# Multi-query attention in float32: how the softmax shifts get from the maxima to the query rows

## Chip, cores and metric

One core of one Trainium2 chip runs the whole program. The metric is the device time of one execution in microseconds (us).

## The reference, cut to what matters

A block of three parts works on x of 2 x 2048 tokens with 512 channels, all in float32: half a mixture-of-experts layer, an attention layer, and the same half layer again. The change is in the attention.

```python
x = x + 0.5 * ffn(layernorm(x))
q = (y @ Wq + bq)      # y = layernorm(x); 16 heads of 32 channels
k, v = y @ Wk + bk, y @ Wv + bv      # one head of keys and values for all queries
scores = einsum("bhsd,btd->bhst", q, k) / sqrt(32)
out = einsum("bhst,btd->bhsd", softmax(scores), v)
x = x + out @ Wo + bo
x = x + 0.5 * ffn(layernorm(x))
```

## The kernel before

The program runs in stages: routing and experts, then `project` (queries, keys, values), then `attention`, then routing, experts and `combine`. Only the end of `project` and `attention` matter here.

**Groups, steps, pairs.** `attention` works through 32 groups G: 8 chunks of 512 queries, times 4 sets of 4 heads. A group has 16 steps of 128 keys. Two steps form a pair p, so a group has 8 pairs, numbered 0 to 7, and `phase(G, p)` of each engine is written for a pair. In a pair TensorE (PE) computes 8 scores blocks (`scores`, L1776: 128 keys by 512 queries, into the 3 banks of `pS`), ScalarE (ACT) takes the exponential of each (`exponential`, L1744, into `prob`), and PE multiplies the probabilities of the pair before with the values (`values`, L1825, into `pO`). GpSimd (POOL) adds probabilities in pairs for the denominators (L1691) and starts a DMA of 1 MB per pair that adds them up (L1707).

**Maxima and shifts.** Softmax needs the maximum of each query's scores beforehand. For that PE computes the scores a second time, turned round (`maxima`, L1797: 128 queries by 512 keys, into the ring `pM` of 4 banks), and VectorE (DVE) reduces each block to one column of `mx` (L1914). A group has 64 such blocks (16 units of 128 queries of one head, 4 blocks each). They are made for the next group between the scores of this one, 8 per pair, one after each scores block. In pairs 6 and 7 they already belong to the group after the next: `AHEAD` is 16. Group 0 makes all 64 blocks of group 1 in its pairs 0 to 5, by `FIRST_BLOCKS` 11 or 10 per pair. Group 0's own maxima are made in `project` (L1298, L1408).

At the end of pair 5 (`SHIFT_PAIR`) DVE's `make_shifts` turns the 64 columns into 16 negated maxima per partition, as a high part that float32r holds and a rest (L1924, L1925, L1928). They lie in `shift`, a tile of 128 x 512 that is zero elsewhere (memset L1976). At the end of pair 6 (`COPY_PAIR`) PE transposes it in four squares of 128 (`transposed_shifts`, L1815) into a bank of the ring `pM`. From there ACT copies two heads (L1749) and DVE two heads (L1935) to rows 96 to 127 of the query tile `qT[g]`, whose rows 0 to 95 hold the queries in three parts. The keys `kT` have ones in rows 96 and 97 and zeros below, so the scores matmul over 128 rows adds the shift of its query: the exponential needs no bias.

**Order and waits.** Each engine's program is written out in this order by hand, and semaphores tie them: a scores block waits until the exponential three blocks before it is done (`s_ex`), a maxima block until its ring bank was reduced (`bank_free`, `s_mr`). The first scores blocks of a group wait for the copies of the shifts. At pair 4 (`SUM_PAIR`) PE sums the denominators of the group before (L1836) and DVE copies them (`copy_d`, L1946); SyncE (SP) sends them through DRAM (L1618, L1620, L1623, L1629). In every fourth group (G = 5, 9, ... 29) pairs 4 to 7 also make an output block (`output`, L1807, added by DVE at L1919).

## Time and profile before

| | us |
|---|---|
| median of 3 runs (lowest, highest) | 3182.35 (3176.6, 3187.31) |
| the profiled execution | 3182.29 |
| its span, from first to last instruction | 3180.6 |
| PE busy in it | 2770.0 |
| POOL busy | 2218.7 |
| DVE busy | 2046.3 |
| ACT busy | 1522.7 |

The span is shown below in stretches of the timeline: each row has a start in us from the span's start, how long the run of instructions took, the engine and the line of code. An engine's row may merge several instructions (x8). What stands in square brackets is how long the engine had been idle before, and whose work released it. Attention lies between about 819 and 2500 us.

### The profile page before, as it was taken

Reading aid. Unit: us, or ns where it says so; the run is one execution under the profiler, and the core shown is the slowest. Engines: PE = TensorE matmul, PEld = TensorE weight load, DVE = VectorE, ACT = ScalarE, POOL = GpSimd, SP = SyncE. Lnnn points to the kernel's source line nnn. Section 1 sums busy time; section 2 is a strip of 40 time slices with the busy share of each in tenths; the row PEclk is TensorE's granted clock in tenths of the full one; section 3 lists DMA queues with packets and bytes.
Section 4 is the critical chain, followed back from the end, with each engine's and each line's share of the span. In section 5 each row is a group of like instructions: output and inputs, shape, how many; then the busy total and the mean of one; then the engine's idle time right before and its main releaser. Section 6 shows DMA issues by size and latency. Waiting matters only on the chain. (4 is left out here: it accounts for less than half of the span.)

```text
span 3180.6 us, 44938 instructions
## 1 busy us (share of the span) xinstructions
PE 2770.0 (87%) x15264; PEld 1651.1 (52%) x15264; DVE 2046.3 (64%) x3922; ACT 1522.7 (48%) x2871; POOL 2218.7 (70%) x1430
## 2 busy tenths in 40 slices
PE   7967777388899999999999999999999776888870
PEld 4644444166455555555555555555554464555540
DVE  7843222267788878788787887887874394333334
ACT  5522222153466656566566665665656351222220
POOL 2248888462489879799798897997978323777770
PEclk9978888689999999999999999999999877999995
DMA  5669999895377777678676776776766364999998
GB/s 211 220 198 244 237 241 242 184 272 189 83 157 161 144 159 147 137 170 160 143 162 134 167 144 139 164 150 155 148 135 140 121 219 135 212 236 240 236 184 322
DMA packets 216987, 575.78 MB, mean 181 GB/s; under 512 B 33980, under 2 KB 35004, under 8 KB 192824
## 3 DMA queue, kind: packets, MB, share of 16 engines
q0 software_dynamic: 87296, 343.98, 53.7%
q1 hardware_dynamic: 125240, 220.55, 21.4%
q10 hardware_dynamic: 4224, 8.39, 0.7%
q8 instruction: 123, 2.02, 0.3%
q14 instruction: 104, 0.85, 0.1%
HBM read 230.94 MB, written 155.24 MB: 121 GB/s over the span
## 5 line engine op out<-in xcount | busy, mean ns | idle before, releaser
L1914 DVE TENSOR_REDUCE attention_mx<-attention_pM 128x1 f32<-128x512 f32 x1984 | 1209.3, 682 | 197.0 <-PE attention_pM L1797 196.3
L1744 ACT ACTIVATE attention_prob<-attention_pS 128x512 f32<-128x512 f32 x2048 | 1032.7, 624 | 592.2 <-PE attention_pS L1776 591.8
L1691 POOL TENSOR_TENSOR attention_pair<-attention_prob 128x1024 f32<-128x1024 f32 x380 | 949.6, 2504 | 210.0 <-ACT attention_prob L1744 199.3
L1776 PE MATMUL attention_pS<-attention_qT,prep_kT 128*128 128x512 f32 x2048 | 840.6, 412 | 3.1 <-ACT attention_prob L1744 2.2
L1797 PE MATMUL attention_pM<-prep_kT,attention_qT 96*128 96x512 f32 x1984 | 788.2, 398 | 1.8 <-DVE attention_mx L1914 1.1
L1776 PEld LDWEIGHTS attention_pS<-attention_qT,prep_kT 128*128 128x128 f32 x2048 | 387.5, 190 | 308.9 <-issue 210.2
L1825 PE MATMUL attention_pO<-attention_prob,attention_v 128*32 128x512 f32 x4096 | 491.7, 598 | 0.0
L768 POOL DMA_INDIRECT sum<-experts_res,c_table x256 | 403.7, 1577 | 125.4 <-issue 79.4
L1797 PEld LDWEIGHTS attention_pM<-prep_kT,attention_qT 96*128 96x128 f32 x1984 | 377.9, 190 | 92.0 <-DVE attention_mx L1914 16.5
L752 POOL DMA_INDIRECT experts_rows<-xn_rows,c_table x256 | 250.7, 979 | 103.8 <-issue 70.1
L797 PE MATMUL experts_pT<-c_ident,experts_rows 128*128 128x128 f32 x1024 | 169.8, 307 | 120.8 <-issue 46.8
L943 DVE TENSOR_SCALAR experts_res<-experts_pD,experts_rows 128x512 f32<-128x512 f32 x128 | 93.5, 749 | 272.8 <-DMA sum<-experts_res,c_table 173.4
L1825 PEld LDWEIGHTS attention_pO<-attention_prob,attention_v 128*32 128x32 f32 x4096 | 110.1, 109 | 252.4 <-issue 155.6
L1691 POOL TENSOR_TENSOR prep_acc<-attention_prob 128x1024 f32<-128x1024 f32 x68 | 165.7, 2449 | 88.6 <-ACT attention_prob L1744 84.1
L797 PEld LDWEIGHTS experts_pT<-c_ident,experts_rows 128*128 128x128 f32 x1024 | 141.0, 209 | 155.8 <-issue 105.4
L922 DVE COPY experts_xT<-experts_pT 128x512 f32<-128x512 f32 x128 | 88.3, 690 | 198.7 <-PE experts_pT L797 133.5
L892 ACT ACTIVATE experts_res<-experts_pD,experts_rows 128x512 f32<-128x512 f32 x128 | 85.3, 686 | 257.6 <-DMA sum<-experts_res,c_table 191.2
L309 POOL TENSOR_TENSOR route_eqp<-route_eq,route_count 128x1536 f32<-128x1536 bf16 (+1 forms) x16 | 48.2, 3012 | 201.7 <-ACT route_count L429 201.7
L1691 POOL TENSOR_TENSOR attention_acc<-attention_prob 128x1024 f32<-128x1024 f32 x64 | 156.7, 2473 | 6.5 <-POOL attention_pair L1691 3.5
L884 ACT ACTIVATE experts_sg<-experts_pU 128x256 f32<-128x256 f32 x80 | 30.7, 384 | 267.8 <-PE experts_pU L814 119.8
L878 ACT ACTIVATE experts_xT<-experts_pT 128x512 f32<-128x512 f32 x128 | 76.5, 597 | 108.4 <-PE experts_pT L797 63.3
L814 PE MATMUL experts_pU<-experts_xT,experts_wup 128*64 128x256 f32 x1024 | 123.2, 395 | 1.0 <-issue 1.0
(181 smaller groups left out, 3135.1 us busy)
## 6 DMA issues: line engine op xcount, KB each, us to landing
prep_acc<-attention_pair POOLq DMA_DIRECT2D x96, 1024.0 KB, 7.6
attention_acc<-attention_pair POOLq DMA_DIRECT2D x90, 1024.0 KB, 7.3
attention_qT<-q_parts SPq DMA_DIRECT2D x96, 256.0 KB
xn_rows<-route_xn SPq DMA_DIRECT2D x16, 1152.0 KB, 6.6
experts_wup<-in_L_ffn_w_up_dram SPq DMA_DIRECT2D x64, 256.0 KB
q_parts<-prep_acc SPq DMA_DIRECT2D x64, 256.0 KB, 4.3
ahead_wup<-in_L_ffn_w_up_dram SPq DMA_DIRECT2D x64, 256.0 KB, 9.0
combine_got<-sum SPq DMA_DIRECT2D x16, 1024.0 KB
```

The lines of the kernel that those rows point to most:

```text
L752: pool.indirect_dma_start(rows[e % RING][:, a * HALVES + h, :], None, xn_d, bass.IndirectOffsetOnAxis(ap=k["table"][:, 2 * e + a, h:h + 1] ...
L768: pool.indirect_dma_start(sums[a], bass.IndirectOffsetOnAxis(ap=k["table"][:, 2 * e + a, h:h + 1], axis=0), res[e % 2][:, a, h, :], None, ...
L797: t = pe.transpose(pT[:, half, o:o + P], rows[e % RING][:, a * HALVES + h, c:C:CK], k["ident"][:, :])
L814: t = pe.matmul(pU[n % 2][a * H:(a + 1) * H, v, :], wts[b][0][:, a, c, v * H:(v + 1) * H], xT[e % 2][:, c, a, :], start=c == 0, stop=c == ...
L922: dve.tensor_copy(xT[e % 2][:, 2:4, a, :], pT[:, 1, :].rearrange("p (c n) -> p c n", c=2)).then_inc(s_cd, 1)
L943: dve.tensor_scalar(res[e % 2][:, 1, h, :], pD[:, h, 1, :], rows[e % RING][:, HALVES + h, C + 2 * e + 1:C + 2 * e + 2], None, ALU.mult).th ...
L1691: pool.tensor_tensor(to[:, part], prob[2 * n % PROBS][:, part], prob[(2 * n + 1) % PROBS][:, part], ALU.add).then_inc(s_pair, 1)
L1744: act.activation(prob[t % PROBS][:, h * QT:(h + 1) * QT], pS[:, at, :], ACT.Exp).then_inc(s_ex, 1)
L1776: pe.matmul(pS[:, n % 3, :], kT[:, key:key + P], qT[g][:, h, :], start=True, stop=True).then_inc(s_sc, 1)
L1797: pe.matmul(pM[:, r % RING, :], qT[g][0:3 * DH, h, t * P:(t + 1) * P], kT[0:3 * DH, key:key + 512], start=True, stop=True).then_inc(s_mp, 1)
L1825: ins = pe.matmul(pO[h * DH:(h + 1) * DH, :], v_sb[:, batch * STEPS + t, :], prob[t % PROBS][:, h * QT:(h + 1) * QT], start=t == 0, stop=t ...
L1914: dve.tensor_reduce(mx[:, unit, part:part + 1], pM[:, r % RING, :], X, ALU.max).then_inc(s_mr, 1)
```

## The change

The shifts take another way to the query tile.

- `shift` shrinks to 128 x 32: two times 16 columns (high part, rest). DVE's `make_shifts` turns it itself, with one transpose that turns each square of 32 x 32 (L1910 of the new kernel), into `turned`. `make_shifts` moves to the end of pair 4, ahead of `copy_d`, and gains waits for its own result and for an older transfer.
- At the end of pair 5 (`PLACE_PAIR`) ACT's queue issues 8 DMAs, each of 16 partitions by 32 elements (2 KB), to rows 96 and 97 of `qT[g]` (L1746 of the new kernel). The first scores block of a group waits for all 8.
- PE's four transposes, the two copies of ACT and the two of DVE, and the bank of the ring that they took are gone, and the memset. The scores matmul reads 98 rows rather than 128.
- 24 blocks of maxima are ahead rather than 16: pairs 5 to 7 work for the group after the next. Group 0 makes the 64 blocks of group 1 in pairs 0 to 4, 13 or 12 per pair, and 24 of group 2 in pairs 5 to 7. Group 30 has none in its pairs 5 to 7, where it had none in pairs 6 and 7.
- The units are numbered with the head outside (`h, t` for `t, h`).

```diff
-                    t, h = unit // HG, unit % HG
+                    h, t = unit // HG, unit % HG
...
-        AHEAD = 2 * HG * 2
-        FIRST_BLOCKS = (11, 11, 11, 11, 10, 10)
+        AHEAD = 2 * HG * 3
+        FIRST_BLOCKS = (13, 13, 13, 13, 12)
...
-        SHIFT_PAIR = 5
-        COPY_PAIR = 6
+        SHIFT_PAIR = 4
+        PLACE_PAIR = 5
...
+        SCORE_ROWS = 3 * DH + 2
...
-        shift = m.sb("shift", [P, HG, HG, DH])
+        shift = m.sb("shift", [P, 2, UNITS])
+        turned = m.sb("turned", [P, 2 * UNITS])
...
-                def copy_shift(G, g, h):
-                    if h == 2:
-                        act.wait_ge(s_x, A + G + 1)
-                    act.activation(qT[g][3 * DH:4 * DH, h, :], pM[h * DH:(h + 1) * DH, shift_at[G] % RING, :], ACT.Copy
-                                   ).then_inc(s_sha, 1)
-
-                for h in (2, 3):
-                    copy_shift(0, 0, h)
+                def place_shift(G):
+                    act.wait_ge(s_turn, A + G + 1)
+                    for a in range(HG):
+                        for r in range(2):
+                            at, to = a * DH + r * UNITS, 3 * DH + r
+                            row = qT[G % GPC][to:to + 1, :, :].rearrange("p h (t n) -> p (h t) n", n=P).bitcast(F32)
+                            act.dma_start(row[:, :, a * DH:(a + 1) * DH], turned[at:at + UNITS, :]
+                                          ).then_inc(s_row[G % 2], 16)
+
+                place_shift(0)
                 for G in range(GROUPS):
                     for t in range(STEPS):
                         for h in range(HG):
                             exponential(G, t, h)
-                        if t == 2 * COPY_PAIR + 1 and G + 1 < GROUPS:
-                            for h in (2, 3):
-                                copy_shift(G + 1, (G + 1) % GPC, h)
+                        if t == 2 * PLACE_PAIR + 1 and G + 1 < GROUPS:
+                            place_shift(G + 1)
...
-                    if t == 0 and h < 2:
-                        pe.wait_ge(s_shd, A + G * 2 + h + 1)
-                    elif t == 0:
-                        pe.wait_ge(s_sha, A + G * 2 + h - 1)
+                    if t == 0 and h == 0:
+                        pe.wait_ge(s_row[G % 2], A + (G // 2 + 1) * 128)
                     key = batch * S + t * P
-                    pe.matmul(pS[:, n % 3, :], kT[:, key:key + P], qT[g][:, h, :], start=True, stop=True
-                              ).then_inc(s_sc, 1)
+                    pe.matmul(pS[:, n % 3, :], kT[0:SCORE_ROWS, key:key + P], qT[g][0:SCORE_ROWS, h, :], start=True,
+                              stop=True).then_inc(s_sc, 1)
...
-                    if old in shift_of:
-                        pe.wait_ge(s_sha, A + (shift_of[old] + 1) * 2)
-                        pe.wait_ge(s_shd, A + (shift_of[old] + 1) * 2)
-                    elif old >= 0:
+                    if old >= 0:
                         pe.wait_ge(s_mr, A + freed[old])
...
-                def transposed_shifts(r, G):
-                    bank_free(r)
-                    pe.wait_ge(s_shift, A + G + 1)
-                    for t in range(HG):
-                        ins = pe.transpose(pM[:, r % RING, t * P:(t + 1) * P],
-                                           shift[:, t, :, :].rearrange("p h d -> p (h d)"), k["ident"][:, :])
-                    ins.then_inc(s_x, 1)
...
-                    if p == COPY_PAIR and G + 1 < GROUPS:
-                        transposed_shifts(r, G + 1)
-                        r += 1
...
                     dve.wait_ge(s_mr, A + done)
+                    if G >= 1:
+                        dve.wait_ge(s_row[(G - 1) % 2], A + ((G - 1) // 2 + 1) * 128)
+                        dve.sem_inc(k["dve_on"], 1)
                     dve.tensor_reduce(whole[:, :], mx[:, :, :], X, ALU.max, negate=True).then_inc(s_mx, 1)
...
+                    dve.tensor_reduce(shift[:, 0, :].bitcast(F32R), mx[:, :, :], X, ALU.max, negate=True).then_inc(s_mx, 1)
                     dve.wait_ge(s_mx, A + (G + 1) * 2)
...
+                    dve.tensor_tensor(shift[:, 1, :].bitcast(F32R), whole[:, :], shift[:, 0, :], ALU.subtract
                                       ).then_inc(s_shift, 1)
-
-                def copy_shift(G, g, h):
-                    if h == 0:
-                        dve.wait_ge(s_x, A + G + 1)
-                    dve.tensor_copy(qT[g][3 * DH:4 * DH, h, :], pM[h * DH:(h + 1) * DH, shift_at[G] % RING, :]
-                                    ).then_inc(s_shd, 1)
+                    dve.wait_ge(s_shift, A + G + 1)
+                    dve.transpose(turned[:, :], shift[:, :, :].rearrange("p r u -> p (r u)")).then_inc(s_turn, 1)
...
-                dve.memset(shift[:, :, :, :], 0.0).then_inc(s_init, 1)
-                dve.wait_ge(s_init, 1)
                 make_shifts(0, 0)
-                for h in range(2):
-                    copy_shift(0, 0, h)
```

The rows that follow are each engine's instructions in the order of the program: line, instruction, output and inputs, shape, and how many in a row. First DVE before the change, in one ordinary group, from its pair 3 on, with the copy of the denominators, `make_shifts` after pair 5, the copies of the shifts after pair 6, and the reciprocal.

```order
L1914 TENSOR_REDUCE attention_mx<-attention_pM 128x1 x32
L1946 COPY attention_d<-attention_pM 128x512
L1914 TENSOR_REDUCE attention_mx<-attention_pM 128x1 x8
L1924 TENSOR_REDUCE attention_whole<-attention_mx 128x16
L1925 TENSOR_REDUCE attention_shift<-attention_mx 128x16
L1928 TENSOR_TENSOR attention_shift<-attention_whole,attention_shift 128x16
L1914 TENSOR_REDUCE attention_mx<-attention_pM 128x1 x8
L1935 CAST attention_qT<-attention_pM 32x512 x2
L1952 RECIPROCAL attention_d_in<-attention_d_in 128x16
```

The same place of the changed kernel:

```order
L1891 TENSOR_REDUCE attention_mx<-attention_pM 128x1 x32
L1904 TENSOR_REDUCE attention_whole<-attention_mx 128x16
L1905 TENSOR_REDUCE attention_shift<-attention_mx 128x16
L1907 TENSOR_TENSOR attention_shift<-attention_whole,attention_shift 128x16
L1910 STREAM_TRANSPOSE attention_turned<-attention_shift 128x32
L1920 COPY attention_d<-attention_pM 128x512
L1891 TENSOR_REDUCE attention_mx<-attention_pM 128x1 x16
L1926 RECIPROCAL attention_d_in<-attention_d_in 128x16
```

The shifts are now made before the denominators are copied, eight maxima earlier, and the two copies after pair 6 are gone.

Next ACT before the change, from the branch into the attention block to group 2: exponentials, and two copies of shifts after each pair 6.

```order
L1732 UNCONDITIONAL_BRANCH
L1749 ACTIVATE attention_qT<-attention_pM 32x512 x2
L1744 ACT_TABLE_LOAD
L1744 ACTIVATE attention_prob<-attention_pS 128x512 x56
L1749 ACTIVATE attention_qT<-attention_pM 32x512 x2
L1744 ACTIVATE attention_prob<-attention_pS 128x512 x64
```

The same of the changed kernel:

```order
L1726 UNCONDITIONAL_BRANCH
L1746 DMA attention_qT<-attention_turned 1x16x32 x8
L1738 ACT_TABLE_LOAD
L1738 ACTIVATE attention_prob<-attention_pS 128x512 x48
L1746 DMA attention_qT<-attention_turned 1x16x32 x8
L1738 ACTIVATE attention_prob<-attention_pS 128x512 x64
```

Eight DMAs now stand in ACT's queue between the exponentials of pair 5 and those of pair 6, where two copies stood between pairs 6 and 7.

Last PE before the change, at the seam of pair 6 and pair 7 of a group: the last blocks of pair 6, the transposes, the values, and the first blocks of pair 7.

```order
L1776 MATMUL attention_pS<-attention_qT,prep_kT 128x512
L1797 MATMUL attention_pM<-prep_kT,attention_qT 128x512
L1815 MATMUL attention_pM<-c_ident,attention_shift 128x128 x4
L1825 MATMUL attention_pO<-attention_prob,attention_v 32x512 x8
L1776 MATMUL attention_pS<-attention_qT,prep_kT 128x512
```

And the changed kernel at such a seam:

```order
L1769 MATMUL attention_pS<-attention_qT,prep_kT 128x512
L1787 MATMUL attention_pM<-prep_kT,attention_qT 128x512
L1807 MATMUL attention_pO<-attention_prob,attention_v 32x512 x8
L1769 MATMUL attention_pS<-attention_qT,prep_kT 128x512
L1787 MATMUL attention_pM<-prep_kT,attention_qT 128x512
```

Four instructions of PE are gone between the maxima and the values; nothing takes their place.

## Rows read from the trace of the kernel before

**Rows 1.** The page, part 1: busy time, share of the span, instructions.

```profile
PE 2770.0 (87%) x15264; PEld 1651.1 (52%) x15264; DVE 2046.3 (64%) x3922; ACT 1522.7 (48%) x2871; POOL 2218.7 (70%) x1430
```

**Rows 2.** Groups by line and shape: busy us, mean ns, idle before, releaser.

```profile
L1744 ACT ACTIVATE attention_prob<-attention_pS 128x512 f32<-128x512 f32 x2048 | 1032.7, 624 | 592.2 <-PE attention_pS L1776 591.8
L1815 PE MATMUL attention_pM<-c_ident,attention_shift 128*128 128x128 f32 x128 | 21.4, 291 | 6.6 <-DVE attention_shift L1928 6.5
```

**Rows 3.** Windows: one ordinary group, busy time and count of each engine.

```profile
916.20:964.90 48.70, 48.70 (x280) 27.93 (x276) 42.53 (x73) 33.38 (x66) 44.32 (x24) 1.00 0.84 174
```

**Rows 4.** Timeline of DVE, pairs 4 to 7 and the next group's pair 0.

```profile
952.45 4.88 DVE L1914 TENSOR_REDUCE attention_mx<-attention_pM 128x1 f32<-128x512 f32 x8 [0.92 <-PE attention_pM L1797]
...
959.96 4.88 DVE L1914 TENSOR_REDUCE attention_mx<-attention_pM 128x1 f32<-128x512 f32 x8 [1.66 <-PE attention_pM L1797]
...
965.75 4.88 DVE L1914 TENSOR_REDUCE attention_mx<-attention_pM 128x1 f32<-128x512 f32 x8 [0.29 <-PE attention_pM L1797]
...
972.37 4.88 DVE L1914 TENSOR_REDUCE attention_mx<-attention_pM 128x1 f32<-128x512 f32 x8
977.96 4.88 DVE L1914 TENSOR_REDUCE attention_mx<-attention_pM 128x1 f32<-128x512 f32 x8 [0.71 <-PE attention_pM L1797]
```

**Rows 5.** Timeline of PE and ACT, pairs 5 to 7 of that group.

```profile
959.72 4.03 ACT L1744 ACTIVATE attention_prob<-attention_pS 128x512 f32<-128x512 f32 x8 [3.48 <-PE attention_pS L1776]
...
962.33 0.19 PEld L1776 LDWEIGHTS attention_pS<-attention_qT,prep_kT 128*128 128x128 f32 x1
...
964.97 0.50 PE L1776 MATMUL attention_pS<-attention_qT,prep_kT 128*128 128x512 f32 x1
...
965.51 4.03 ACT L1744 ACTIVATE attention_prob<-attention_pS 128x512 f32<-128x512 f32 x8 [1.76 <-PE attention_pS L1776]
...
968.89 0.66 PE L1815 MATMUL attention_pM<-c_ident,attention_shift 128*128 128x128 f32 x4
...
971.33 0.50 PE L1776 MATMUL attention_pS<-attention_qT,prep_kT 128*128 128x512 f32 x1
```

**Rows 6.** Timeline of ACT, pair 6 of an output group.

```profile
2373.59 4.03 ACT L1744 ACTIVATE attention_prob<-attention_pS 128x512 f32<-128x512 f32 x8 [5.37 <-PE attention_pS L1776]
```

**Rows 7.** DMA issues: by line ns min/median/max; SP's timeline in that group.

```profile
L1618 SPq DMA_DIRECT2D d_parts<-attention_d x124: 215/253/1056, 909.6 to 2469.0; - x124
...
958.32 1.39 SPq L1618 DMA_DIRECT2D d_parts<-attention_d  x4
...
978.31 3.29 SPq L1629 DMA_DIRECT2D attention_d_rec<-d_parts  x4
...
L1013 ACTq DMA_DIRECT2D out_dram<-combine_got x8: 378/378/430, 3123.2 to 3175.8; - x8
```

**Rows 8.** Timeline of group 0: its start, and two of its pairs.

```profile
819.17 0.48 DVE L1976 MEMSET attention_shift<- 128x512 f32 x1 [3.31 <-DVEq L41]
...
820.07 0.19 DVE L1928 TENSOR_TENSOR attention_shift<-attention_whole,attention_shift 128x16 f32<-128x16 f32 x1
...
822.36 0.76 PE L1776 MATMUL attention_pS<-attention_qT,prep_kT 128*128 128x512 f32 x1 [0.86 <-DVE attention_qT L1935]
...
845.47 6.67 DVE L1914 TENSOR_REDUCE attention_mx<-attention_pM 128x1 f32<-128x512 f32 x11 [0.71 <-PE attention_pM L1797]
...
859.65 6.07 DVE L1914 TENSOR_REDUCE attention_mx<-attention_pM 128x1 f32<-128x512 f32 x10 [0.72 <-PE attention_pM L1797]
```

**Rows 9.** Timeline of ACT in group 31, two pairs without maxima blocks.

```profile
2440.74 4.03 ACT L1744 ACTIVATE attention_prob<-attention_pS 128x512 f32<-128x512 f32 x8 [1.40 <-PE attention_pS L1776]
2446.17 4.03 ACT L1744 ACTIVATE attention_prob<-attention_pS 128x512 f32<-128x512 f32 x8 [1.40 <-PE attention_pS L1776]
```

**Rows 10.** Landing: all transfers of `d_parts` (min/median/max), and its small load (page, part 6).

```profile
DMA to landing us min/median/max: 1.5/5.1/7.7
...
attention_d_in<-d_parts SPq DMA_DIRECT2D x31, 8.0 KB, 1.6
```

More of the change, by code:

```diff
@@ L1515, in attention @@
         s_xs = m.sem("xs")
-        s_init = m.sem("init")
         s_sc = m.sem("sc")
@@ L1537, in attention @@
         s_lon = m.sem("lon")
-        s_x = m.sem("x")
-        s_sha = m.sem("sha")
-        s_shd = m.sem("shd")
+        s_turn = m.sem("turn")
+        s_row = m.sems("row", 2)
         def o_raw(g):
@@ L1557, in output_in @@
             return OUT_PAIRS.index(k) if G % GPC == 1 and G > GPC and k in OUT_PAIRS else None
-        at_bank, at_count, freed, shift_at, outputs_done = {}, {}, [], {}, {}
+        at_bank, at_count, freed, outputs_done = {}, {}, [], {}
         def count_items():
@@ L1569, in count_items @@
                         freed.append(count)
-                    if k == COPY_PAIR and G + 1 < GROUPS:
-                        shift_at[G + 1] = len(freed)
-                        freed.append(None)
                     if output_in(G, k) is not None:
@@ L1580, in count_items @@
             return count
-        shift_at[0] = 0
-        freed.append(None)
         ITEMS_ALL = count_items()
-        shift_of = {n: G for G, n in shift_at.items()}
         END = at_bank[GROUPS - 1, 0]
@@ L1733, in _ @@
             def _(act):
-                begin(act, s_ex, s_sha)
+                begin(act, s_ex, *s_row)
                 def exponential(G, t, h):
@@ L1757, in _ @@
                             exponential(G, t, h)
-                        if t == 2 * COPY_PAIR + 1 and G + 1 < GROUPS:
-                            for h in (2, 3):
-                                copy_shift(G + 1, (G + 1) % GPC, h)
+                        if t == 2 * PLACE_PAIR + 1 and G + 1 < GROUPS:
+                            place_shift(G + 1)
             @block.tensor
             def _(pe):
-                begin(pe, s_sc, s_pv, s_lsum, s_mp, s_x)
+                begin(pe, s_sc, s_pv, s_lsum, s_mp)
                 def scores(G, t, h):
@@ L1790, in maxima @@
                     unit, part = n // BLOCKS, n % BLOCKS
-                    t, h = unit // HG, unit % HG
+                    h, t = unit // HG, unit % HG
                     c, g = divmod(G, GPC)
@@ L1883, in phase @@
                             values(G - 1, STEPS + t)
-                pe.wait_ge(s_init, 1)
-                transposed_shifts(0, 0)
                 for G in range(GROUPS):
@@ L1908, in _ @@
             def _(dve):
-                begin(dve, s_mr, s_mx, s_shift, s_shd, s_dc, s_rec, s_oc, s_lrec, s_lon)
+                begin(dve, s_mr, s_mx, s_shift, s_turn, s_dc, s_rec, s_oc, s_lrec, s_lon)
                 def maxima(r, count, n):
@@ L1923, in make_shifts @@
                     dve.wait_ge(s_mr, A + done)
+                    if G >= 1:
+                        dve.wait_ge(s_row[(G - 1) % 2], A + ((G - 1) // 2 + 1) * 128)
+                        dve.sem_inc(k["dve_on"], 1)
                     dve.tensor_reduce(whole[:, :], mx[:, :, :], X, ALU.max, negate=True).then_inc(s_mx, 1)
-                    dve.tensor_reduce(shift[:, :, :, 0].bitcast(F32R).rearrange("p t h -> p (t h)"), mx[:, :, :], X,
-                                      ALU.max, negate=True).then_inc(s_mx, 1)
+                    dve.tensor_reduce(shift[:, 0, :].bitcast(F32R), mx[:, :, :], X, ALU.max, negate=True).then_inc(s_mx, 1)
                     dve.wait_ge(s_mx, A + (G + 1) * 2)
-                    dve.tensor_tensor(shift[:, :, :, 1].rearrange("p t h -> p (t h)"), whole[:, :],
-                                      shift[:, :, :, 0].rearrange("p t h -> p (t h)"), ALU.subtract
+                    dve.tensor_tensor(shift[:, 1, :].bitcast(F32R), whole[:, :], shift[:, 0, :], ALU.subtract
                                       ).then_inc(s_shift, 1)
-                def copy_shift(G, g, h):
-                    if h == 0:
-                        dve.wait_ge(s_x, A + G + 1)
-                    dve.tensor_copy(qT[g][3 * DH:4 * DH, h, :], pM[h * DH:(h + 1) * DH, shift_at[G] % RING, :]
-                                    ).then_inc(s_shd, 1)
+                    dve.wait_ge(s_shift, A + G + 1)
+                    dve.transpose(turned[:, :], shift[:, :, :].rearrange("p r u -> p (r u)")).then_inc(s_turn, 1)
                 def copy_o(c, g):
@@ L1963, in phase @@
                         make_shifts(G + 1, count)
-                    if p == COPY_PAIR and G + 1 < GROUPS:
-                        for h in range(2):
-                            copy_shift(G + 1, (G + 1) % GPC, h)
-                        r += 1
                     if output_in(G, p) is not None:
@@ L1974, in phase @@
                         reciprocals(G - 1)
-                dve.memset(shift[:, :, :, :], 0.0).then_inc(s_init, 1)
-                dve.wait_ge(s_init, 1)
                 make_shifts(0, 0)
-                for h in range(2):
-                    copy_shift(0, 0, h)
                 for G in range(GROUPS):
```

## Prediction

> **What bounds the kernel now.** I read the page's busy times first [rows 1]: PE is busy for 87% of the span, POOL for 70%. Averages over stages prove little, so the next view is one ordinary group of the attention [rows 3]: 48.70 us, PE busy through all of it at a granted clock of 1.00, POOL busy for 44.32, DVE for 42.53, ACT for 33.38. PE sets the pace of a group. ACT's idle time says the same: 592 us before its exponentials, nearly all put down to PE's scores [rows 2].
>
> The timeline of DVE shows the beat of the pairs, since the first reduction of a pair follows PE's first maxima block [rows 4]. From pair 5 to pair 6 it is 965.75 - 959.96 = 5.79 us. From pair 6 to the next group's pair 0, two pairs, it is 977.96 - 965.75 = 12.21 us, where two plain pairs take 11.58. So the shifts cost 0.63 us per group. PE's own rows show most of it: four transposes of 0.66 us in all stand between maxima and values [rows 5], and pair 6 lasts from 964.97 to 971.33 = 6.36 us, 0.57 more than 5.79. The other 0.06 comes in pair 7.
>
> PE is not alone, however. ACT's 8 exponentials of a pair take 4.03 us, then ACT idles for 1.76 until the next pair's first scores block [rows 5]. Within the pair ACT is close behind PE: the weights of the last scores block load at 962.33 and need the fifth exponential, which is done at about 959.72 + 5 x 4.03/8 = 962.24. PE has 0.09 us to spare. What makes ACT start a pair late comes out at PE, but for 0.09 us.
>
> **The change, part by part.** I work against the profiled execution, 3182.29 us, which is the median of the runs (3182.35) to 0.1 us. A measurement of this kernel can tell about 0.3% (9.5 us) from no change.
>
> *Removed: transposes, copies and their bank.* 31 groups are prepared inside the loop. 30 give back 0.63 us. The last (G = 30, ACT-paced there) gives perhaps 0.5. Sum: -19.4 us. The copies of ACT and DVE themselves were hidden and count for nothing more. POOL has to follow: it is busy 44.32 us in a group that becomes 48.1 long, so 3.8 are left and it can.
>
> *Moved: maxima blocks, 24 ahead.* In group 0 DVE sets the pace: 11 reductions take 6.67 us, 10 take 6.07, and each pair has about 0.71 idle [rows 8], so 0.607 per block. Before, pairs 0 to 5 take 4 x 7.38 + 2 x 6.78 = 43.1 us, pairs 6 and 7 2 x 5.79 (without the shifts' part). Now pairs 0 to 4 take 4 x (7.89 + 0.71) + (7.28 + 0.71) = 42.4 and three pairs 5.79 each. Difference: 42.4 + 17.4 - 43.1 - 11.6 = +5.1 us. In return group 30 has no maxima in pair 5. A pair without them takes 2446.17 - 2440.74 = 5.43 us [rows 9], not 5.79: -0.4. Sum: +4.7 us. The number of maxima blocks is unchanged.
>
> *Added at the start of group 0.* Here nothing covers the new path. The memset's 0.5 us goes, so the rest of the shifts is done at 820.07 + 0.19 - 0.5 = 819.8 [rows 8]. The turn on DVE has no row; it lies between 0.19 (the subtraction on 16 columns, which it resembles) and 0.61 (a reduction of 512). I take 0.3. Eight issues of about 0.29 us (below) end at 822.4. The last transfer lands 1.6 us later if it is as quick as the small load of 8 KB, 5.1 if it is like the median of that traffic [rows 10]; no other transfer runs then but the last of a stage, so 1.6: 824.0 against 822.36 before. The first score there took 0.76 us against 0.50 later [rows 8, 5], so PE starts slowly and might do so for longer. Term: +2 us, bounds +1 and +5.5.
>
> *Added in every group: eight DMA issues on ACT's queue.* This is the disputed term. Issues of 2 KB rows by SP have a median of 0.253 us, and four in a row took 1.39 us [rows 7]: 0.25 to 0.35 each, with gaps. With 0.29, eight take 2.3 us, at 0.35 2.8. ACT is idle for 1.76 there. Besides, a DMA needs only the queue, not the engine: its issue may begin when the last exponential is handed over. Its scores block is ready some 0.3 us before the exponential begins and its own duration is 0.62, so up to 0.75 us more is free. Bounds at 0.29 and 0.35: no lead, 2.8 - 1.76 - 0.09 = 0.95 us per group; full lead, 0. Where it can be felt are 24 of the 31 groups: in the 7 output groups ACT's idle before pair 6 is 5.37 us [rows 6], enough for anything near. So the term is 0 to +23 us. I take 0.1 us a group, +2.4, since DMA traffic will make some issues dearer than the median.
>
> By the Trainium skill (Advanced Engine Details and Errata, "Engine Queue Depths") ScalarE has a queue of 8 instructions before it, so the sequencer can run ahead. By that rule the lead is there in full and the term would be 0, the sum 2.4 us lower. No row of this trace shows it for a DMA on ACT.
>
> *Added on DVE: the turn, and two waits.* They hold up `copy_d` behind them, by some 1 us at the end of pair 4. DVE idles for 1.66 us before its first reduction of pair 5 [rows 4], and SP, which waits for the copy, has time: its chain ends a group later. The wait for the older transfers is long met. Cost 0. DVE loses two copies of pair 6, which were covered too.
>
> *The landing.* The transfers are issued at the end of pair 5 and needed after pairs 6 and 7, 11.6 us later less 2.5 of issuing. The longest landing of that kind of traffic is 7.7 us [rows 10]. Cost 0. The scores over 98 rows rather than 128 cost the same: 512 columns move either way.
>
> **Sum.** -19.4 + 4.7 + 2.0 + 2.4 = -10.3 us. Forecast: **3172.0 us**, 0.3% less.
>
> **Rivals.**
>
> *A. ACT becomes late for pair 6.* This one ends on the slow side. Place: ACT's queue between pairs 5 and 6; who waits is PE's last scores blocks of pair 6, and behind them its values. Price: 24 x (8c - 1.76 - L - 0.09) us, with c the cost of an issue and L the lead. For it: SP's issues grow when the 16 DMA engines are full. Four issues of 64 KB took 3.29 us, 0.82 each, and a single 2 KB issue up to 1.06 [rows 7]; in this group DMA is busy at 84% [rows 3]; the only issues from ACT that the trace has took 0.378 us [rows 7]. Against it: the median. Without stall the sum is -12.7. With L = 0.75 the gain is gone at c = 0.39 and the kernel is 9.5 us slower at c = 0.44 us; without the lead at c = 0.30 and 0.35. At c = 0.378 and no lead it costs 24 x 1.17 = 28 us: 3198. At c = 0.45 with the lead: 24 x 1.0 = +24, 3194.
>
> The Trainium skill speaks for this rival (Perfetto Trace Analysis, "DMA Instruction — HWDGE (DVE, Sync)"): the two issuing sequencers share one descriptor generator and wait for its lock, and the buffers behind it can fill. By that rule ACT's issues would lengthen whenever SP's are under way. The trace shows lengthened issues on SP alone, and here SP issues one DMA near that place.
>
> *B. A middle case of A,* with 0.3 to 0.6 us per group: +7 to +14 on -12.7 gives 3177 to 3184, no change.
>
> *C. The time freed on PE isn't given back.* POOL might set the pace of pairs 5 to 0, where each pair has two additions and a DMA start, or ACT might. Then only the added terms are left: +4.7 + 2 = 3189. Against it: POOL's 3.8 us of slack [rows 3], and ACT waiting for PE.
>
> *D. The change doesn't do what it says:* if the rows arrived after the group's start, PE would wait there. A landing of 12 us rather than 7.7 would be needed; at 1 us over, 31 us dearer.
>
> **How the numbers follow.** The forecast with a stall of at most 0.2 us per group: 0.50. Better than that (no stall, a shorter start), 3165 to 3169: 0.07. B: 0.22. A in full: 0.12. C: 0.07. D: 0.02. The line at -0.3% is 3172.8 us, which my forecast hardly passes; of its 0.50 I count 0.38 beyond it. Faster: 0.38 + 0.07 = 0.45, and 0.02 of B for luck, 0.47. Same: 0.12 + 0.20 + 0.04 of C and D = 0.36. Slower: 0.12 of A and 0.05 of C and D = 0.17. The range must take in the better case, B, C and the lower half of A: 3163 to 3194.
>
> **What would show it.** In the profile after, an ordinary group should last 48.1 us, the pair from pair 6 to 7 5.79. If ACT's row before pair 6's exponentials shows the issues ending more than 0.1 us after PE's first scores block, A or B holds, and pair 6 is longer than 5.79 by as much. The mean of an issue on ACT's queue is to be near 0.29 us; 0.4 or more makes the forecast wrong. DVE's pairs in group 0 with 13 reductions should last 8.6 us. The first scores block of group 0 should start at about 824.0. If groups last 48.7 with PE idle or POOL without gaps, C holds.

## The result, and the profile after

The changed kernel takes **3342.57 us** (median of 4 runs, 3336.64 to 3345.16), the kernel before 3183.4 beside it. The ratio is **1.05**, 95% interval 1.0477 to 1.0523: 159 us slower, where I had forecast 10 us faster. The time lies far outside my range. Rival A, the one on the slow side, is what happened, at a price that none of my bounds for it reached.

First the page of the changed kernel, as [rows 1]: PE is busier by 61 us although it has less to do, while DVE, ACT and POOL are less busy than before.

```profile
PE 2831.1 (85%) x15136; PEld 1673.3 (50%) x15136; DVE 2016.7 (60%) x3889; ACT 1498.2 (45%) x2807; POOL 2216.7 (66%) x1430
```

The start of `make_shifts` marks a group. Two in a row in DVE's timeline show an ordinary group, and the first and last show all 30 intervals.

```profile
868.12 0.22 DVE L1904 TENSOR_REDUCE attention_whole<-attention_mx 128x16 f32<-128x64 f32 x1 [0.18 <-DVE attention_mx L1891]
...
1032.64 0.22 DVE L1904 TENSOR_REDUCE attention_whole<-attention_mx 128x16 f32<-128x64 f32 x1 [0.18 <-DVE attention_mx L1891]
...
1087.20 0.22 DVE L1904 TENSOR_REDUCE attention_whole<-attention_mx 128x16 f32<-128x64 f32 x1 [0.18 <-DVE attention_mx L1891]
...
2572.72 0.22 DVE L1904 TENSOR_REDUCE attention_whole<-attention_mx 128x16 f32<-128x64 f32 x1 [0.18 <-DVE attention_mx L1891]
```

An ordinary group now lasts 54.6 us, not 48.70 [rows 3], and not the 48.1 that I expected.

Where in the group? The timeline of ACT and its queue (ACTq) between pairs 5 and 6 answers it, as [rows 5] did before:

```profile
980.37 3.53 ACT L1738 ACTIVATE attention_prob<-attention_pS 128x512 f32<-128x512 f32 x7 [3.48 <-PE attention_pS L1769]
983.65 0.53 ACTq L1746 DMA_DIRECT2D attention_qT<-attention_turned  x1
983.73 0.66 ACT L1738 ACTIVATE attention_prob<-attention_pS 128x512 f32<-128x512 f32 x1
984.21 5.99 ACTq L1746 DMA_DIRECT2D attention_qT<-attention_turned  x7
990.33 2.08 ACT L1738 ACTIVATE attention_prob<-attention_pS 128x512 f32<-128x512 f32 x4 [5.93 <-issue]
```

The eight issues last from 983.65 to 990.20, 6.55 us, 0.82 each in the mean. ACT's exponentials stop for 5.93 us, where they used to stop for 1.76. But the eight are not alike. Timelines of narrow windows take them one by one: the first costs 0.53 us, the next five 0.61 each, the last two more than twice as much. Here are the sixth to the eighth:

```profile
986.77 0.61 ACTq L1746 DMA_DIRECT2D attention_qT<-attention_turned  x1
987.41 1.39 ACTq L1746 DMA_DIRECT2D attention_qT<-attention_turned  x1
988.83 1.37 ACTq L1746 DMA_DIRECT2D attention_qT<-attention_turned  x1
```

PE's timeline shows what the stop does:

```profile
986.91 0.39 PE L1787 MATMUL attention_pM<-prep_kT,attention_qT 96*128 96x512 f32 x1
990.97 0.80 PE L1769 MATMUL attention_pS<-attention_qT,prep_kT 98*128 98x512 f32 x1 [3.67 <-ACT attention_prob L1738]
991.57 0.63 PE L1787 MATMUL attention_pM<-prep_kT,attention_qT 96*128 96x512 f32 x1
991.99 0.63 PE L1769 MATMUL attention_pS<-attention_qT,prep_kT 98*128 98x512 f32 x1
992.42 0.63 PE L1787 MATMUL attention_pM<-prep_kT,attention_qT 96*128 96x512 f32 x1
```

PE fills its three banks of scores, then stands for 3.67 us. When it goes on, its blocks follow each other every 0.43 us, not every 0.23. The windows of the same stretch (time, then busy time and count of PE, PEld, DVE, ACT, POOL, then the granted clock, the DMA engines' busy share and GB/s) name the reason:

```profile
980.40:986.10 5.70, 5.70 (x33) 3.32 (x32) 4.88 (x8) 4.00 (x8) 3.80 (x3) 1.00 0.84 167
986.10:990.30 4.20, 1.20 (x6) 0.63 (x4) 1.89 (x3) 0.00 (x0) 3.14 (x2) 0.92 0.81 160
990.30:992.50 2.20, 1.53 (x4) 1.24 (x5) 0.27 (x1) 2.08 (x4) 0.00 (x0) 0.50 0.91 180
992.50:996.50 4.00, 4.00 (x16) 2.21 (x18) 3.35 (x6) 2.40 (x4) 2.12 (x1) 0.50 0.02 1
```

After the stand the granted clock is 0.50, the lower of its two levels (1.2 rather than 2.4 GHz). Finer windows put the fall at about 989.7, while PE still stands, and the return at about 996.5. So a group pays twice: once for the issues, once for the clock. Pair 6 starts with PE's scores at 985.62 and pair 7 at 997.84, 12.2 us for 5.79. PE's higher busy time is this slow work.

What makes the last two issues dear? Two more windows, of the second to sixth issue and of the last two, show a difference in the DMA engines' share: 0.30 and 1.19 (it can pass 1, since a transfer's whole time is put at its start).

```profile
984.21:987.38 3.17, 3.09 (x22) 1.32 (x14) 2.25 (x5) 0.19 (x1) 3.17 (x3) 1.00 0.30 57
987.38:990.20 2.82, 0.00 (x0) 0.00 (x0) 0.91 (x2) 0.00 (x0) 1.86 (x1) 0.90 1.19 235
```

POOL has issued the pair's transfer of 1 MB at 986.01, and the last two issues fall into it; SP issues nothing between 986.64 and 996.53. But full DMA engines alone are not enough. The first issue, at 983.65, cost only 0.53 us at a share of 1.32, and at the start of the attention, where the same eight issues run from 819.14 to 824.22 beside the load of Wo, each costs 0.60 or 0.61 us in windows as full:

```profile
820.00:821.00 1.00, 0.00 (x0) 0.00 (x0) 0.00 (x0) 0.00 (x0) 0.00 (x0) 0.50 1.01 387
821.00:822.00 1.00, 0.00 (x0) 0.00 (x0) 0.00 (x0) 0.00 (x0) 0.00 (x0) 0.50 1.06 412
```

No run here settles the cause.

### The profile page after: what moved, and what is told of

Read it like the earlier page. It is cut to its first block and busy times, and to the rows that moved or that the text cites. A ratio compares the mean times of both kernels' runs of the same rounds, so it can differ in the third digit from the quotient of the medians.

```text
span 3334.6 us, 44712 instructions
## 1 busy us (share of the span) xinstructions
PE 2831.1 (85%) x15136; PEld 1673.3 (50%) x15136; DVE 2016.7 (60%) x3889; ACT 1498.2 (45%) x2807; POOL 2216.7 (66%) x1430
## 3 DMA queue, kind: packets, MB, share of 16 engines
q0 software_dynamic: 87296, 343.98, 50.8%
## 5 line engine op out<-in xcount | busy, mean ns | idle before, releaser
L1738 ACT ACTIVATE attention_prob<-attention_pS 128x512 f32<-128x512 f32 x2048 | 1044.4, 621 | 774.0 <-PE attention_pS L1769 623.9
L1769 PE MATMUL attention_pS<-attention_qT,prep_kT 98*128 98x512 f32 x2048 | 872.4, 428 | 112.4 <-ACT attention_prob L1738 99.7
L1787 PE MATMUL attention_pM<-prep_kT,attention_qT 96*128 96x512 f32 x1984 | 814.0, 411 | 3.0 <-DVEq L1922 1.0
L1769 PEld LDWEIGHTS attention_pS<-attention_qT,prep_kT 98*128 98x128 f32 x2048 | 402.3, 197 | 442.8 <-issue 222.9
L1807 PE MATMUL attention_pO<-attention_prob,attention_v 128*32 128x512 f32 x4096 | 507.5, 614 | 0.0
L1787 PEld LDWEIGHTS attention_pM<-prep_kT,attention_qT 96*128 96x128 f32 x1984 | 393.9, 199 | 94.0 <-DVE attention_mx L1891 16.3
L309 POOL TENSOR_TENSOR route_eqp<-route_eq,route_count 128x1536 f32<-128x1536 bf16 (+1 forms) x16 | 48.2, 3011 | 200.9 <-ACT route_count L429 200.9
```

The source lines that it names most:

```text
L1738: act.activation(prob[t % PROBS][:, h * QT:(h + 1) * QT], pS[:, at, :], ACT.Exp).then_inc(s_ex, 1)
L1769: pe.matmul(pS[:, n % 3, :], kT[0:SCORE_ROWS, key:key + P], qT[g][0:SCORE_ROWS, h, :], start=True, stop=True).then_inc(s_sc, 1)
L1787: pe.matmul(pM[:, r % RING, :], qT[g][0:3 * DH, h, t * P:(t + 1) * P], kT[0:3 * DH, key:key + 512], start=True, stop=True).then_inc(s_mp, 1)
L1807: ins = pe.matmul(pO[h * DH:(h + 1) * DH, :], v_sb[:, batch * STEPS + t, :], prob[t % PROBS][:, h * QT:(h + 1) * QT], start=t == 0, stop=t ...
```

## The experiments

The kernel before was measured again beside the experiments: its median is 3177.85 us beside the first set of runs below (no placing, issued by SP, three per gap, 24 ahead), 3177.96 beside the second (through DRAM, five and three, SP behind the stores, both transfers by SP), 3176.65 beside the last (six and two, seven and one, store by SP). Each ratio is taken against the one beside it. I call the theory Q: ACT's queue is held by the issues, PE stands, and its clock falls.

**Do the issues cause it?** The eight DMAs are issued only for groups 0 to 3. Later groups use the rows that these left, so their shifts are not their own.

```diff
-                        if t == 2 * PLACE_PAIR + 1 and G + 1 < GROUPS:
+                        if t == 2 * PLACE_PAIR + 1 and G + 1 < GPC:
...
-                    if t == 0 and h == 0:
+                    if t == 0 and h == 0 and G < GPC:
...
-                    if G >= 1:
+                    if 1 <= G <= GPC:
```

> The changed kernel, but the eight DMAs are issued only for groups 0 to 3; later groups use the rows that these left, so the shifts of groups 4 to 31 are those of earlier groups. Theory Q (ACT's queue is held by the issues, PE stands, and its clock falls afterwards): an ordinary group falls from 54.5 us to 48.1, its pair from pair 6 to 7 from 12.2 to 5.8, granted clock 1.00; three groups still pay 6.4 us. Whole kernel about 3183 - 19.4 + 4.7 + 3.5 + 3 x 6.4 = 3191 us. Rival R (the cost lies in the scores over 98 rows, in the new order of DVE, or in 24 blocks ahead): groups stay at 54 us, kernel 3330 or more.

Measured: 3194.4 us, ratio 1.0047 (1.0031 to 1.0062). Its `make_shifts` in DVE's timeline, once the DMAs have stopped:

```profile
1034.60 0.22 DVE L1904 TENSOR_REDUCE attention_whole<-attention_mx 128x16 f32<-128x64 f32 x1 [0.18 <-DVE attention_mx L1891]
1082.51 0.22 DVE L1904 TENSOR_REDUCE attention_whole<-attention_mx 128x16 f32<-128x64 f32 x1
1130.57 0.22 DVE L1904 TENSOR_REDUCE attention_whole<-attention_mx 128x16 f32<-128x64 f32 x1
```

Groups of 47.9 and 48.1 us. The first three intervals, with DMAs, are 54.3, 58.9 and 54.7. Scores over 98 rows, the new order of DVE and the 24 blocks ahead stay in this kernel, so they don't cost the 6.4 us, and the 0.6 us per group that the transposes took is really given back. Rival C falls with it: POOL follows. I had expected 3191 us.

**Is it ACT, or the transfers?** The same eight DMAs, issued by SP behind the load of the denominators.

```diff
-                            act.dma_start(row[:, :, a * DH:(a + 1) * DH], turned[at:at + UNITS, :]
-                                          ).then_inc(s_row[G % 2], 16)
...
                                  ).then_inc(s_di, 16)
+                    if G + 2 < GROUPS:
+                        place_shift(G + 2)
```

> The same eight DMAs per group, issued by SP after it has issued the load of the denominators (about the start of pair 6), not by ACT. Theory Q: groups of 48.1 us, kernel 3183 - 19.4 + 4.7 + 3.5 = 3172 us, whatever an issue costs on SP. If an issue of this shape is as dear on SP as on ACT (0.5 to 0.6 us without load), the shape makes it dear; if 0.25 to 0.35, ACT's queue does. Rival T (the transfers themselves, their landing or their traffic, cost the time): 3330 us stays, or PE waits for the rows at a group's start.

Measured: 3251.17 us, ratio 1.0232 (1.0216 to 1.0249). My 3172 was wrong, and the row that says why is that of the line's instructions, with who waited for them:

```profile
L1603 SPq DMA_DIRECT2D attention_qT<-attention_turned x256: 502/591/2226, 816.7 to 2498.0; - x128
...
  PE attention_pS L1771: 64.6, 23
DMA to landing us min/median/max: 1.6/4.5/8.0
```

ACT is free, but the eight issues occupy SP for 7.8 us, from the start of pair 6, and PE then waits at the start of a group for rows that have not landed, 23 times (once of them for 12 us at the start of the attention, where no work covers it; the other 22 make 52.5 us). After some of these waits its clock falls too (after 2.61 us at 1683.78, a mean of 0.76 over 14 us). That is my rival D, alive after all in this arrangement. The run also tells what is dear: on SP an issue of this shape has a minimum of 0.502 and a median of 0.591 us, on ACT 0.510 and 0.611. It is the shape of the transfer, not the engine that issues it. SP's 2 KB rows, at 0.253 [rows 7], were the wrong neighbour.

The same on SP, but right behind the stores of the denominators:

```diff
+                    if G + 2 < GROUPS:
+                        place_shift(G + 2)
                     sp.wait_ge(s_do, A + 64 * (G + 1))
...
-                    if G + 2 < GROUPS:
-                        place_shift(G + 2)
```

> As the run with the issues on SP, but SP issues the eight right behind the four stores of the denominators, 5 to 6 us earlier, while it waits for these to land. Theory: what cost the other SP run its time was that the rows landed after the group's start (PE waited up to 4 us for them, 23 times); here they land before. Groups of 48.1 us, kernel 3178 - 18.6 + 4 + 4 + some us in groups 1 and 2 = 3172 us. Rival: SP's own chain (denominators to d_in to DVE's reciprocals in pair 6) becomes 5 to 8 us later and DVE waits for it, 1 us or more per group: 3200.

Measured: 3226.74 us, ratio 1.0144 (1.0125 to 1.0162). The rows are in time now (PE waits once, at the very start), and the rival stated there holds, at a higher price than its 3200. DVE's reciprocals, by line:

```profile
L1928 DVE RECIPROCAL attention_d_in<-attention_d_in x31: 244/253/253, 927.3 to 2514.9; 128x16 f32<-128x16 f32 x31
its engine sat idle before it (us, times) until:
  DMA attention_d_in<-d_parts: 82.0, 24
```

SP's chain of the denominators is late by the eight issues, and DVE waits for it 24 times. Neither of the two places that I tried on SP's queue holds eight such issues for nothing; POOL's queue I did not try.

**How does the cost grow with the number of issues in one gap?** Four runs move DMAs of the eight on ACT's queue to other gaps, by a table in place of `PLACE_PAIR`; here the first, with 2 after pair 4, 3 after pair 5 and 3 after pair 6.

```diff
-        PLACE_PAIR = 5
+        PLACES = {9: (0, 1), 11: (2, 3, 4), 13: (5, 6, 7)}
...
-                        if t == 2 * PLACE_PAIR + 1 and G + 1 < GROUPS:
-                            place_shift(G + 1)
+                        if t in PLACES and G + 1 < GROUPS:
+                            place_shift(G + 1, PLACES[t])
```

> The same eight DMAs on ACT's queue, but 2 after pair 4, 3 after pair 5 and 3 after pair 6. Theory Q: ACT has 1.76 us of idle and 0.65 of lead in each gap; three issues of 0.6 to 0.8 us make 1.8 to 2.4, so a stall of 0 to 0.3 us, twice a group, PE's clock stays at 1.00, kernel 3172 to 3185 us. A rival by which the sum of the issue times counts wherever they stand: as the changed kernel, 3340 us.

> The eight DMAs on ACT's queue, 5 after pair 5 and 3 after pair 6. Theory Q: five issues of 0.6 to 0.8 us are 3.0 to 4.0, against a gap of 1.76 and a lead of 0.65, so PE is held 0.6 to 1.6 us per group (24 groups): 3190 + 14 to 38 us = 3205 to 3230. If PE's clock falls only after an idle time such as the 3.7 us of the changed kernel, it stays at 1.00 here and pair 6 is longer by the stall alone; if 1 us is enough, PE's blocks take 0.43 rather than 0.23 us afterwards and the pair is longer by 3 us or more.

> Six of the eight DMAs after pair 5, two after pair 6. With five PE was held 0.5 us a group and its clock stayed at 1.00, with eight 6.4 us at a clock of 0.50 afterwards. If only the issue times count, six cost 0.6 to 0.8 us more than five: groups of 49.2 to 49.4 us. If the clock falls already, the blocks after the stall take 0.43 us rather than 0.23 and the group is 2 us longer than that: 51.

> Seven after pair 5, one after pair 6. Issue times alone: 1.2 to 1.6 us more than with five, groups of 49.9 to 50.3 us. With a fall of the clock after PE has stood for 2 to 3 us: 52 to 53 us. Together with the runs of five, six and eight this tells the share of the issues from that of the clock, and after how long a stand it fell in this kernel.

| DMAs after pair 5 | kernel, us | ratio (interval) | most frequent ordinary group, us | issues after pair 5 take | PE stands |
|---|---|---|---|---|---|
| 3 (and 2, 3) | 3196.38 | 1.0056 (1.0041 to 1.0072) | 48.2 | 1.79 us | 0 |
| 5 (and 3) | 3191.89 | 1.0037 (1.0023 to 1.005) | 48.6 | 3.09 us | 0.21 us |
| 6 (and 2) | 3213.83, one run | - | 49.3 | 3.73 us | 0.85 us |
| 7 (and 1) | 3296.12, one run | - | 52.2 to 53.8 | 5.13 us | 2.26 us |
| 8, the change | 3342.57 | 1.05 (1.0477 to 1.0523) | 54.5 | 6.55 us | 3.67 us |

From five to six a group grows by 0.7 us, one issue. From six to seven it grows by 3 to 4.5. Of that 1.4 us is the seventh issue, a dear one, and the stand grows by as much. The timelines of PE after the stand show where the rest comes from. With six it goes on at full pace, the next block 0.34 us later and then every 0.24:

```profile
1026.04 0.50 PE L1769 MATMUL attention_pS<-attention_qT,prep_kT 98*128 98x512 f32 x1 [0.85 <-ACT attention_prob L1738]
1026.38 0.40 PE L1787 MATMUL attention_pM<-prep_kT,attention_qT 96*128 96x512 f32 x1
1026.62 0.41 PE L1769 MATMUL attention_pS<-attention_qT,prep_kT 98*128 98x512 f32 x1
```

Its windows show the full clock:

```profile
1026.00:1032.00 6.00, 5.96 (x32) 3.16 (x33) 4.13 (x9) 4.37 (x9) 4.45 (x4) 1.00 0.75 146
```

With seven it starts at full pace and falls to 0.43 per block about 0.8 us later:

```profile
1038.36 0.50 PE L1769 MATMUL attention_pS<-attention_qT,prep_kT 98*128 98x512 f32 x1 [2.26 <-ACT attention_prob L1738]
...
1039.19 0.51 PE L1787 MATMUL attention_pM<-prep_kT,attention_qT 96*128 96x512 f32 x1
1039.50 0.63 PE L1769 MATMUL attention_pS<-attention_qT,prep_kT 98*128 98x512 f32 x1
1039.94 0.63 PE L1787 MATMUL attention_pM<-prep_kT,attention_qT 96*128 96x512 f32 x1
```

and the windows before and behind that point show the granted clock at 1.00 and 0.52:

```profile
1038.30:1039.20 0.90, 0.84 (x4) 0.60 (x4) 0.07 (x1) 0.90 (x4) 0.00 (x0) 1.00 0.79 164
1039.20:1042.60 3.40, 3.40 (x12) 2.02 (x14) 2.91 (x5) 2.77 (x6) 1.55 (x1) 0.52 0.60 117
```

With eight the clock is low from the first block on. So the step from six to seven is made of both: 1.4 us of issue, and 1.5 to 3 us of slow blocks.

The length of the stand alone does not tell whether the clock falls. In the run with six PE stands 0.84 to 0.86 us in sixteen groups and keeps the full clock after each. In six more groups, where an issue was held up, it stands longer. After 1.32, 1.88, 2.22 and 2.52 us the clock fell (a mean of 0.76 to 0.88 over 14 us around them); after 1.78 and 2.44 us it stayed at 1.00.

Two of these runs missed what I had expected. Five and three is faster than my 3205 to 3230: the five issues take 3.09 us in an ordinary group, and PE stands 0.21 us, not 0.6 to 1.6. Three per gap is slower than my 3172 to 3185, and no better than five and three. Most of its groups are shorter, but its first two intervals take 53.1 and 54.6 us, where those of five and three take 47.7 and 50.8. Its first two issues come right after pair 4, where the turned shifts are not ready yet in the first groups: ACT's queue waits for them and ACT stops for 6.36 us (to 872.75 in its timeline).

**24 ahead alone.** The kernel before, with transposes and copies, and only the maxima moved.

```diff
-        AHEAD = 2 * HG * 2
-        FIRST_BLOCKS = (11, 11, 11, 11, 10, 10)
+        AHEAD = 2 * HG * 3
+        FIRST_BLOCKS = (13, 13, 13, 13, 12)
...
-        SHIFT_PAIR = 5
+        SHIFT_PAIR = 4
```

> The kernel before with the maxima 24 blocks ahead (13, 13, 13, 13, 12 in group 0), shifts made after pair 4; transposes and copies stay. My sum: +5.1 us in group 0, -0.4 in group 30: 3188 us, ratio 1.0015. Rival: DVE is not the pace in group 0 and the term is 0; or the pairs of 13 cost more than 8.6 us each.

Measured: 3181.89 us, ratio 1.0012 (1.0003 to 1.0021): +4.0 us beside 3177.85, with 1 to 7 in the interval. Its pairs of 13 start at 836.98 and 845.57, 8.59 us apart:

```profile
836.98 7.87 DVE L1914 TENSOR_REDUCE attention_mx<-attention_pM 128x1 f32<-128x512 f32 x13 [0.71 <-PE attention_pM L1797]
845.57 7.87 DVE L1914 TENSOR_REDUCE attention_mx<-attention_pM 128x1 f32<-128x512 f32 x13 [0.72 <-PE attention_pM L1797]
```

**Fewer issues.** Two transfers in place of eight, both on ACT's queue: the turned tile to DRAM after pair 4, from there to both rows after pair 5.

```diff
+                    act.dma_start(t_d[G % 2, :, :], turned[:, :]).then_inc(s_away, 16)
...
+                    act.wait_ge(s_away, A + 16 * (G + 1))
+                    row = qT[G % GPC][3 * DH:3 * DH + 2, :, :].rearrange("r h (t a n) -> r (h t) a n", a=HG, n=DH)
+                    act.dma_start(row.bitcast(F32), t_d[G % 2, :, :].rearrange("(a r u) n -> r u a n", a=HG, r=2)
+                                  ).then_inc(s_row[G % 2], 16)
```

> The changed kernel with two DMAs per group in place of eight, both on ACT's queue: the turned tile goes to DRAM after pair 4 (one transfer, 128 rows), and from there to rows 96 and 97 after pair 5 (one transfer, 128 pieces of 128 bytes). Theory Q (the number of issues at 0.6 to 0.8 us is what holds ACT): an issue of up to 1.3 us fits a gap of 1.76 plus the lead, so groups of 48.1 us, no fall of PE's clock, kernel 3178 - 18.6 + 4 (24 ahead) + 6 (start, two landings) = 3169 us plus some us in groups 1 and 2. Rival: the issue grows with the number of pieces (8 times as many), 0.6 x 4 or more in one DMA: then the gap after pair 5 is too small and the kernel stays above 3200.

Measured: 3177.06 us, ratio 0.9995 (0.9985 to 1.0005), the same as before, and 5% less than the change; I had expected 3169. The two DMAs by line, and ACT's timeline between pairs 4 and 6:

```profile
L1744 ACTq DMA_DIRECT2D t_parts<-attention_turned x32: 321/321/368, 814.9 to 2417.0; - x32
```

```profile
L1749 ACTq DMA_DIRECT2D attention_qT<-t_parts x32: 617/633/1206, 819.6 to 2421.6; - x32
```

```profile
973.41 0.63 ACTq L1749 DMA_DIRECT2D attention_qT<-t_parts  x1
973.48 0.67 ACT L1740 ACTIVATE attention_prob<-attention_pS 128x512 f32<-128x512 f32 x1
975.91 4.03 ACT L1740 ACTIVATE attention_prob<-attention_pS 128x512 f32<-128x512 f32 x8 [1.76 <-PE attention_pS L1775]
```

ACT's idle before pair 6 is 1.76 us again and PE's scores end it. A load of 128 pieces costs 0.63 us to issue, hardly more than one of 16 pieces: the number of DMAs counts. The 18 us that 31 groups save are spent on the 24 blocks ahead (4), a longer start (8.3 us from `make_shifts` to the first score, for 3.2 before), and groups 0 to 2, whose intervals are 49.6 and 53.1.

**Two transfers and 16 blocks ahead.** To win these 4 us back, the shifts are made after pair 5 again. Once SP issues both transfers, once SP the store and ACT the load after pair 6.

```diff
-        AHEAD = 2 * HG * 3
-        FIRST_BLOCKS = (13, 13, 13, 13, 12)
+        AHEAD = 2 * HG * 2
+        FIRST_BLOCKS = (11, 11, 11, 11, 10, 10)
...
-        SHIFT_PAIR = 4
+        SHIFT_PAIR = 5
```

> Two transfers per group through DRAM, both issued by SP, and the maxima again only 16 blocks ahead with the shifts made after pair 5. Two issues of at most 0.6 us and two landings of 2 to 4 us fit the 11 us between the end of pair 5 and the group's start. Expected: 3178 - 18.6 + 5 (start) = 3165 us, faster than both kernels. Rival: the second transfer lands late (landings up to 8 us were seen) and PE waits at the group's start: 3180 to 3210 us.

> Two transfers through DRAM: SP issues the store after pair 5, ACT the load of the rows after pair 6 (0.63 us, in a gap of 1.76); 16 blocks ahead as before. Groups of 48.1 us; the rows have 7 us to land. Expected 3178 - 18.6 + 5 (start) + 3 = 3168 us, faster than both kernels by 0.3%. Rival: the load lands later than 7 us in some groups, as in the run where SP issued both (5 of 31 waited, up to 4 us): 3178 to 3184.

Measured: 3184.04 us, ratio 1.0013 (1.0004 to 1.0023), and 3184.77 us, 1.0018 (1.0006 to 1.003). Both are slightly slower than the kernel before, near the times of the rivals stated there. Most ordinary groups last 48.1 us, but five intervals of the first kernel and four of the second last 3.3 to 5.2 us longer than their like. In the second kernel ACT's timeline shows one of them:

```profile
973.72 0.63 ACTq L1754 DMA_DIRECT2D attention_qT<-t_parts  x1
974.48 4.04 ACT L1749 ACTIVATE attention_prob<-attention_pS 128x512 f32<-128x512 f32 x8 [3.81 <-DMA t_parts<-attention_turned]
```

The store was issued at 966.98 and had landed only at 973.7. ACT's queue waits for it, and its exponentials behind it: they stop for 3.81 us rather than 1.76. PE then stands 1.55 us, its granted clock is 0.50 from 977.2 to 980.5, and the group is 3.8 us longer. A landing of 6.7 us is rare (the median of such stores is 1.4), but a queue that waits for it passes it on. No version that I ran beats the kernel before by more than the noise.

## Why the prediction was wrong

- **What bounds the kernel, and ACT's slack.** Right. The gap of 1.76 us and the 0.09 us to spare were the right rows: the stall of PE follows from them.
- **Removed: -19.4 us.** Right in kind and nearly in size: groups of 48.1 us where the issues are gone, 31 x 0.6 = 18.6.
- **Moved: +4.7 us.** Right: +4.0, pairs of 13 at 8.59 us.
- **Start: +2 us.** Too small, inside its bounds. From the start of `make_shifts` to the first score it took 2.7 us before and 3.2 with the memset; now 825.45 - 818.30 = 7.15, so +4. The eight issues took 5.08 us there, not 2.3, as this timeline shows; the turn was 0.21 us, not 0.3.

```profile
818.30 0.22 DVE L1904 TENSOR_REDUCE attention_whole<-attention_mx 128x16 f32<-128x64 f32 x1 [3.19 <-DVEq L41]
...
819.14 5.08 ACTq L1746 DMA_DIRECT2D attention_qT<-attention_turned  x8
...
825.45 0.76 PE L1769 MATMUL attention_pS<-attention_qT,prep_kT 98*128 98x512 f32 x1 [12.28 <-DMA attention_qT<-attention_turned]
```

- **Eight issues on ACT's queue: +2.4 us, bounds 0 to 23.** This step failed. I took 0.29 us for an issue and 0.35 as the upper bound, from 2 KB rows sent by SP, and set aside the 0.378 us that the only issues by ACT showed. The measured price is 0.635 at the start, gaps included, and 0.82 in an ordinary group, which is six issues at 0.53 to 0.61 and two at 1.37 to 1.39. The formula itself holds: 8 x 0.82 = 6.55, less 1.76, 0.62 of lead and 0.09, is 4.08 us of stall.
- **The lead.** I left it open. The first issue starts at 983.65, before the last exponential at 983.73, so ACT's queue does run ahead of the engine. The trace agrees as far as that with the rule of the Trainium skill (Advanced Engine Details and Errata, "Engine Queue Depths"); a depth of 8 no run here shows. The lead saved 6.55 - 5.93 = 0.62 us, so the term is far from the 0 that I had worked out for a full lead.
- **What the sum lacked.** No term said that a PE that stands comes back slower. [Rows 8] had a sign of it: the first score of the attention took 0.76 us, after PE had stood between the stages, and I used it for the start alone. The fall adds 2.3 us to a stall of 4.08, so 6.4 of 54.5 us; over 23 ordinary intervals it comes to about 150 us, some more where an issue was held up longer.
- **Rival A.** Right in place and in the wait it names. Its price at c = 0.82 would have been 24 x 4.08 - 12.7 = +85 us; with the clock 24 x 6.4 - 12.7 = +141. I gave it 0.12, on the strength of a median of another shape. Its reason, dearer issues when the DMA engines are full, fits the last two of the eight, but neither the first nor the eight at the start; that SP's issues lengthen ACT's is not seen here, since none was under way beside the two dear ones.
- **Landing: no cost.** Right for the change (PE waits once, at the start), wrong when SP issued after the load of the denominators. Rival D asked for a landing of 12 us, but by my own numbers 11.6 - 2.5 = 9.1 would have been enough.

In the sum: over the 30 intervals the changed kernel takes 2572.72 - 868.12 = 1704.6 us. The run with 24 ahead alone takes 1560.4 (861.46 to 2421.89). The difference of 144 is 18 saved and 162 of stall. With 4 for the blocks ahead and 4 at the start it makes 152, beside 154 us between the two spans (3334.6 and 3180.6). That the two agree so well is luck in part: the 30 intervals leave out the last stall, in group 30, some 6 us more, and the medians of the kernel before differ by as much between the two measurements (3183.4 and 3177.85).

One small thing stays open. In groups 1 and 2 the subtraction of `make_shifts` takes 1.3 and 3.0 us, not 0.18, and holds DVE up; the kernel before has it once, at 2.4. I made no run on it.

## What to carry to other kernels

Price a DMA issue by a row of the same shape, and on a queue that feeds a pacing chain multiply it by the count before anything else: eight transfers of 2 KB move 16 KB and take 6.55 us of ACT's queue. Allow for single issues that cost double (1.4 for 0.61 us here). Compare that block with the idle time of the queue's engine in that one gap, not with its mean idle share (ACT was idle for half the span). And where a stall would make PE stand, add the slow blocks after it as a term of their own.

## What the runs showed that I had not expected

- The issue of 16 pieces of 128 bytes into one row of SBUF costs 0.50 to 0.51 us at least, from SP and from ACT alike. The store of a 128 x 32 tile to DRAM costs 0.32, and the load of 128 pieces into two rows 0.62. The piece count is not what makes it dear. What is, I have not tested.
- The Trainium skill calls the time to initiate a DMA "usually small relative to the DMA itself" (DMA: Bandwidth & Descriptors, "Issuing engines are not separate DMA queues"). For transfers this small it is not small: in the changed kernel one issue takes 0.61 us at the median, of the 3.1 from its start to the landing, and eight in a row take 6.55.
- PE kept its full clock after standing 0.85 us and lost it after the stands of 2.26 and 3.67 shown above, but between 1.3 and 2.5 us it went either way. After the stand of 3.67 us shown above the clock was at 0.50 for some 6.8 us, from before PE went on until 5.5 us after.
